# Weight sums moved into block attention, M into the placing gap, a router with stationary columns, and combining gathers inside the direct part

## The chip, the core and the metric

One core of a Trainium2 chip runs the whole kernel as one program. The metric is the device time of one execution in microseconds (us), as the median of several. The engines are TensorE (PE, with its weight loads as PEld), VectorE (DVE), ScalarE (ACT), GpSimd (POOL) and SyncE (SP), which issues the plain DMAs; POOL issues the indirect DMAs (gathers by a column of row numbers).

## The reference, cut to what matters

The model has four residual layers on x of 2048 rows by 512 (two sequences of 1024, 16 tiles of 128 rows). `_L0_attn_b_ref` is called on x of shape (2, 1024, 512), so its softmax runs over a sequence of 2 and its scores come down to the difference of two tokens.

```python
x = L0_attn_a_inputs
x = x + _L0_attn_a_ref(_layernorm(x), ...)      # convolution, then block attention, 16 heads
x = x + _L0_ffn_ref(_layernorm(x), ...)         # 16 experts, top 2
x = x + _L0_attn_b_ref(_layernorm(x), ...)      # 32 heads, 8 key/value groups
x = x + _L0_ffn_ref(_layernorm(x), ...)         # the same expert layer again

def _L0_ffn_ref(hid, gate_w, u, g, d):
    logits = x @ gate_w.T                        # 16 columns
    vals, idx = top_k(softmax(logits), 2); vals = vals / sum(vals)
    h = silu(x @ g.T) * (x @ u.T)                # 56 wide for each expert
    out = einsum('bei,hei,be->bh', h, d_r, w)    # w holds vals at the two chosen experts
```

## The kernel before, in words

The stages stand one after the other, each a block of its own; a block ends when all engines have reached its end.

`conv_stage` and `attention_a_stage` are the first layer. Block attention does 4 groups of 16 steps of four heads each. In a step DVE masks the scores and takes their maximum, ACT exponentiates, POOL divides by the sums (`normed`), PE turns the probabilities and multiplies them with the values.

`moe_stage` is the expert layer, run 0 after block attention and run 1 at the end. It has three parts.

1. *Routing*: for each of 16 tiles DVE normalises x, PE turns it (`turn`), ACT copies the turned tile, and PE multiplies it with the router's 16 columns (`router`: the turned tile stationary, 16 columns moving). `choose` on DVE takes the top two for every four tiles, and `rank` counts on PE. Then `placing` on DVE works out where every row goes, `invert` on PE turns that into row numbers, and `indices` finishes them. Meanwhile SP loads the experts' weights and stores the normalised rows, ACT splits the down weights into a high part (`high_down`) and POOL takes the low part (`low_down`).
2. *Slots*: 47 slots of 128 rows, each of one expert. POOL gathers the rows of a slot, PE turns them, multiplies with gate and up, later turns the hidden rows of four slots and multiplies with down; DVE evicts each result, and SP stores it to `y`. In run 0 POOL also does `head_sum` between the gathers, from slot 14 on: the sum over the four heads of a group of attention b's output weights (`wpT`, 1 MB for each of 8 groups, loaded by SP between the stores), kept in `wsum`.
3. *Combining*: POOL gathers for each tile the rows of its two experts from `y` (32 gathers, a ring of 8 buffers), and DVE adds each to x times its weight.

`attention_b_stage` is the third layer. Its `direct_part` does what doesn't depend on the softmax: DVE takes moments and normalises x, POOL takes the difference of the two sequences, PE turns all three, ACT and DVE split them into high and low. PE also makes M, the sum over the 8 groups of a value matrix times `wsum` (`share`, four products a group, between the transposes), and then x of both sequences times M, tile by tile; DVE adds the result to x. Its `head_part` does 8 groups of 8 units, each unit with queries, key products and output products.

Semaphores set the order; each engine's order is that in which its block is written. `product3` is a product of three matmuls with operands split into high and low parts.

Of the kernel before, what the change touches and what calls it, by code (L numbers as in the profile page):

```python
# [14 lines left out]
P = 128  # L15
# [287 lines left out]
def attention_a_stage(nc, psum, sem, x_sb, ident, qkvT, pre, entry, dram):  # L303
    with ExitStack() as ctx:
# [27 lines left out]

        score_ps = [psum[:, b, :] for b in (0, 1)]
# [19 lines left out]
        def _(act):  # L353
# [17 lines left out]
            def group(i, last):  # L371
                for u in range(STEPS + DRAIN):
# [37 lines left out]
                    if u in proj_at and not last:  # L410
                        q_out(i + 1, proj_at[u][2])

# [12 lines left out]
        def _(dve):  # L425
# [16 lines left out]
            def group(i, last):  # L442
                for u in range(STEPS + DRAIN + 1):
# [51 lines left out]
        def _(pool):  # L495
            pool.wait_ge(pre["in"], pre["total"])
            with pool.Fori(0, GROUPS) as i:

                xg = x_sb[:, ds(GT * i, GT), :]
# [112 lines left out]
RING = 8  # L612
QUADS = (SLOT_TILES + QUAD - 1) // QUAD
DOWN_CHUNKS = EXPERTS // 2
DOWN_USES = [(DOWN_CHUNKS - k + 2) // 3 for k in range(3)]
Y_USES = [(SLOT_TILES - k + 3) // 4 for k in range(4)]
X_OUTS = TILES // 4
X_USES = [(SLOT_TILES - k + RING - 1) // RING for k in range(RING)]
RING_USES = [n + PAIRS // RING for n in X_USES]


class Shared:

    def __init__(self, buf, sem, x_sb, dram):
# [4 lines left out]
        self.r_raw = buf("f_r_raw", [P, KT, EXPERTS])  # L629
        self.set, self.consts_in = sem("f_set"), sem("f_consts_in")  # L630
        self.used = {
            "hot_set": 1, "tables_in": 16, "var": TILES, "std": GROUPS, "xn": TILES, "turned": TILES, "xT": TILES,
            "logits": TILES, "lg": GROUPS, "both": GROUPS, "consts": 2, "ranked": 1, "vec": 0, "placed": 2, "hot": 3,
            "inverted": 1, "idx": 1, "ej": 1, "dlt": 1, "exped": 1, "wts": 1, "d_hi": DOWN_CHUNKS, "d_lo": DOWN_CHUNKS,
            "gu_in": 16, "wp_in": 16 * KVB, "wsum1": KVB, "wsum": KVB, "tr": SLOT_TILES, "xTs": SLOT_TILES, "gu": SLOT_TILES,
            "silu": QUADS, "mul": QUADS, "hi": QUADS, "lo": QUADS, "hTt": QUADS, "hTc": QUADS, "y": SLOT_TILES,
            "yo": SLOT_TILES, "y_added": PAIRS, "out": 0,
        }
        self.vec = 0
        self.sems = {n: sem("f_" + n) for n in self.used}  # L640
        self.d_in = [sem(f"f_d_in{k}") for k in range(len(DOWN_USES))]
        self.ring = [sem(f"f_ring{k}") for k in range(RING)]
        self.stored = [sem(f"f_stored{k}") for k in range(len(Y_USES))]
# [7 lines left out]


def moe_stage(nc, psum, sem, entry, ident, dram, run, out, wsum, wv_in):

    raw, x_sb = entry.raw, entry.x_sb
    xn_d, y_d = dram[f"xn{run}"], dram[f"y{run}"]
    XG, XT, YO, CHUNK, CHUNKS, RAWS = RING, 3, len(Y_USES), EXPERTS // DOWN_CHUNKS, DOWN_CHUNKS, len(DOWN_USES)
    PAIR = 2 * INTER
    HEADS_AT = 14
    STEPS_S = SLOT_TILES + 11  # L660
    with ExitStack() as ctx:  # L661
# [4 lines left out]
        down = buf("down", [PAIR, EXPERTS, 2, DM], F32R)  # L666
        xg = buf("xg", [P, XG, DM])
        xT = buf("xT", [P, XT, KT * P])
        yo = entry.xn
        stats = buf("stats", [P, TILES, 6])  # L670
        mv = buf("mv", [P, TILES, 2])
        std = buf("std", [P, TILES])
        rstd = buf("rstd", [P, TILES])
# [10 lines left out]
        pos = buf("pos", [P, 4, PAIRS])  # L684
        posi = buf("posi", [P, PAIRS], I32)
# [1119 lines left out]
```

## Time and profile before

| | us |
|---|---|
| median of 3 runs (lowest, highest) | 1422.13 (1421.99, 1423.39) |
| the profiled execution's own time | 1416.25 |
| its span | 1414.5 |
| PE, DVE, ACT, POOL busy | 1175.2, 769.9, 447.3, 427.4 |
| mean granted TensorE clock | 0.894 of full speed |

Times in the rows below are from the start of the span. Run 0 of the expert layer stands at 387 to 649, the direct part at 649 to 738, the head part at 738 to 1193, run 1 from 1193 to the end. A busy PE is an engine with a matmul under way, not one at its peak; in the rows a 32-bit matmul of 512 columns shows as two instructions.

### The profile page before, as it was taken

How to read it: one execution, taken by the hardware profiler on the slowest of the kernel's cores; microseconds unless marked ns; L12 is line 12 of the kernel's file. 1: busy time of each engine (PE TensorE's matmuls, PEld its weight loads, DVE VectorE, ACT ScalarE, POOL GpSimd, SP SyncE). 2: the span in 40 equal slices, each digit the busy share in tenths (PEclk: the TensorE clock that was granted, in tenths of full speed). 3: DMA queues.
4: the chain of work that ended last, by engine and by line, in shares of the span. 5: the costliest groups of instructions: out<-in, count | busy, mean ns of one | idle time of the engine just before them, and what ended most of it. 6: DMA issues, size and time to landing. Idle time of an engine off the chain costs nothing. (4 is left out here: it accounts for less than half of the span.)

```text
span 1414.5 us, 19981 instructions
## 1 busy us (share of the span) xinstructions
PE 1175.2 (83%) x6477; PEld 976.6 (69%) x6478; DVE 769.9 (54%) x1416; ACT 447.3 (32%) x1182; POOL 427.4 (30%) x355
## 2 busy tenths in 40 slices
PE   6998899999884957606999999999999997949930
PEld 5887777787683846503677888888888886939920
DVE  6303655656466323457526656665666568554554
ACT  3103879797732412101203121111211211424400
POOL 3001233333224665372101221221221200446335
PEclk9999999999955978957999999999999998559975
DMA  7000000000073665563002111221211102627658
GB/s 271 0 0 0 1 1 0 0 0 1 7 257 124 192 227 194 192 187 104 19 16 89 45 45 33 57 60 30 59 45 45 38 0 101 215 73 242 198 192 264
DMA packets 53947, 128.25 MB, mean 91 GB/s; under 512 B 9575, under 2 KB 9703, under 8 KB 52464
## 3 DMA queue, kind: packets, MB, share of 16 engines
q1 hardware_dynamic: 41232, 93.68, 19.9%
q0 software_dynamic: 12640, 33.58, 8.4%
q8 instruction: 45, 0.74, 0.2%
q14 instruction: 30, 0.25, 0.1%
HBM read 97.86 MB, written 37.22 MB: 96 GB/s over the span
## 5 line engine op out<-in xcount | busy, mean ns | idle before, releaser
L1602 DVE SCALAR_TENSOR_TENSOR x_sb<-psum,h_small,x_sb 128x512 f32<-128x512 f32 x256 | 191.6, 748 | 15.3
L504 POOL TENSOR_TENSOR a_prob<-a_prob,a_rsum 128x512 f32<-128x512 f32 x64 | 66.6, 1041 | 171.3 <-DVE a_rsum L459 171.3
L815 POOL DMA_INDIRECT f_xg<-xn,f_idx x94 | 94.5, 1005 | 76.1 <-DVE f_idx L992 36.3
L870 ACT ACTIVATE f_xT<-psum 128x512 f32<-128x512 f32 x94 | 56.1, 597 | 173.8 <-PE psum L1132 173.8
L1146 PE MATMUL psum<-f_gu,f_xT 128*128 x752 | 104.1, 284 | 0.5 <-issue 0.3
L64 PE MATMUL psum<-h_q_hi,b_xT_hi 128*128 128x512 f32 x256 | 101.3, 396 | 1.6 <-DVE h_q_lo L81 1.6
L1051 DVE COPY f_xn<-psum 128x512 f32<-128x512 f32 x94 | 64.0, 686 | 67.9 <-PE psum L1170 66.6
L66 PE MATMUL psum<-h_q_hi,b_xT_lo 128*128 128x512 f32 x256 | 99.9, 390 | 0.0
L65 PE MATMUL psum<-h_q_lo,b_xT_hi 128*128 128x512 f32 x256 | 99.9, 390 | 0.0
L395 ACT ACTIVATE a_prob<-a_prob,a_shift 128x128 f32<-128x128 f32 x256 | 99.3, 397 | 0.7 <-DVE a_shift L462 0.2
L1146 PEld LDWEIGHTS psum<-f_gu,f_xT 128*128 128x128 f32 x752 | 97.1, 202 | 2.3 <-issue 1.7
L1132 PE MATMUL psum<-ident,f_xg 128*128 128x128 f32 x376 | 62.8, 294 | 40.6 <-DMA f_xg<-xn,f_idx 40.5
L827 POOL DMA_INDIRECT f_xg<-y,f_posi x64 | 69.5, 1086 | 65.6 <-DMA y<-f_xn 46.6
L1132 PEld LDWEIGHTS psum<-ident,f_xg 128*128 128x128 f32 x376 | 50.2, 153 | 54.1 <-DMA f_xg<-xn,f_idx 44.4
L1589 DVE TENSOR_TENSOR wsum<-psum,wsum 128x512 f32<-128x512 f32 x64 | 44.3, 692 | 75.4 <-PE psum L66 75.4
L1068 DVE SCALAR_TENSOR_TENSOR x_sb<-f_xg,f_wts,x_sb 128x512 f32<-128x512 f32 x64 | 47.5, 753 | 55.8 <-DMA f_xg<-y,f_posi 55.8
L1363 PE MATMUL psum<-wsum,f_xn 128*128 128x512 f32 (+1 forms) x64 | 31.0, 633 | 55.7 <-PEq L661 55.7
L1541 ACT ACTIVATE h_small<-h_small 128x4 f32<-128x4 f32 x64 | 13.1, 204 | 199.0 <-DVE h_small L1591 199.0
L587 PE MATMUL psum<-a_probT,a_vo 128*128 128x128 f32 x512 | 70.1, 280 | 4.4 <-ACT a_probT L386 2.3
L81 POOL TENSOR_TENSOR h_kv_lo<-f_raw,h_kv_hi 128x512 fp32r<-128x512 f32 x14 | 17.8, 1292 | 172.6 <-ACT h_kv_hi L76 172.6
L587 PEld LDWEIGHTS psum<-a_probT,a_vo 128*128 128x128 f32 x512 | 62.3, 191 | 10.8 <-ACT a_probT L386 10.6
L1170 PE MATMUL psum<-f_down,f_hT 112*128 x188 | 66.4, 442 | 1.4 <-DVE f_hT L1045 1.4
(215 smaller groups left out, 2895.0 us busy)
## 6 DMA issues: line engine op xcount, KB each, us to landing
y<-f_xn SPq DMA_DIRECT2D x94, 256.0 KB, 3.1
f_raw<-in_wB SPq DMA_DIRECT2D x80, 256.0 KB, 2.7
xn<-f_xg SPq DMA_DIRECT2D x32, 256.0 KB, 7.3
f_raw<-in_wpT SPq DMA_DIRECT2D x8, 1024.0 KB, 6.0
f_gu<-in_gate_up SPq DMA_DIRECT2D x2, 3584.0 KB, 12.5
f_raw<-in_down SPq DMA_DIRECT2D x16, 448.0 KB, 5.0
out<-x_sb SPq DMA_DIRECT2D x8, 512.0 KB, 4.3
x_sb<-in_x SPq DMA_DIRECT2D x3, 1024.0 KB, 12.1
```

The costliest lines, as they stand in the source:

```text
L64: pe.matmul(out, w_hi, x_hi, start=first, stop=False)
L65: pe.matmul(out, w_hi, x_lo, start=False, stop=False)
L66: return pe.matmul(out, w_lo, x_hi, start=False, stop=last)
L395: act.activation(p, p, ACT.Exp, bias=shift[:, u % 2, m:m + 1], scale=SCALE_A, accum_out=sums[:, u % 2, m:m + 1]).then_inc(s["exp_done"], 1)
L504: pool.tensor_tensor(p, p, rsum[:, u % 2, :].unsqueeze(2).broadcast_to([P, HPS, P]), ALU.mult).then_inc(s["normed"], 1)
L587: ins = pe.matmul(out_ps[b % 2][:, 0:P], vo[:, t % 4, m * W:(m + 1) * W], probT[:, t % 2, m * P:(m + 1) * P], start=c == 0 and m == 0, sto ...
L815: pool.indirect_dma_start(out=xg[:, j % XG, :], out_offset=None, in_=xn_d, in_offset=bass.IndirectOffsetOnAxis(ap=idx[:, j:j + 1].bitcast( ...
L827: pool.indirect_dma_start(out=xg[:, n % XG, :], out_offset=None, in_=y_d, in_offset=bass.IndirectOffsetOnAxis(ap=posi[:, col:col + 1].bitc ...
L1132: ins = pe.transpose(xt_ps[j % 2][:, k * P:(k + 1) * P], xg[:, j % XG, k * P:(k + 1) * P], ident[:, :])
L1146: ins = pe.matmul(gu_ps[q % 2][:, j % QUAD, :], xT[:, j % XT, k * P:(k + 1) * P], gu[:, ds(expert[j], 1), k * PAIR:(k + 1) * PAIR].squeeze ...
L1170: ins = pe.matmul(y_ps[j % 3], hT[:, q % 2, cols], down[:, ds(expert[j], 1), a, :].squeeze(1), start=a == 0, stop=a == 1)
L1602: dve.scalar_tensor_tensor(xt, psum[:, 4 + r, :], prob[:, t % 2, r:r + 1], xt, ALU.mult, ALU.add).then_inc(s["o_added"], 1)
```

## The change

- **Weight sums.** `head_sum` moves from the slots of run 0 to POOL's stream of block attention, as three additions of 512 columns a group instead of one of 1024 and one of 512; the sums go to DRAM.
- **Ahead.** DVE takes the moments of the first 12 tiles, and normalises the first 4, in the last group of block attention; for run 1 it does the moments of 8 tiles and normalises 4 at the start of the head part. ACT takes the roots there.
- **Router.** The 16 columns are stationary and four turned tiles (512 columns) move: four products for four tiles instead of sixteen. The 16 rows of logits are then copied by ACT and turned back by PE.
- **Weights.** The gate and up weights come in four parts between the stores of the normalised rows. The down weights lie as a high part in partitions 0 to 63 and a low part in 64 to 127, so that the hidden rows are split after turning (ACT the high part, DVE the low part) and not before.
- **M.** The eight `share` calls go to run 0 of the expert layer: four between `rank` and `invert`, four behind `invert`. SP loads what they need after the down weights are split. ACT copies M to SBUF before the slots.
- **Direct part.** The combining of run 0 goes into the direct part, two tiles (one of each sequence) at a time: gather, combine, moments, root, normalise (now on ACT), difference, turn, split, product, add. POOL gathers two pairs ahead. Run 1 combines at its end as before.

```diff
@@ block attention
+        @block.sync
+            def load_heads(g):
+                if g:
+                    sp.wait_ge(entry.sums["wsum"], g)
+                sp.dma_start(wp[:, 0:QPG, :], dram["wpT"][g, :, :, :]).then_inc(entry.sums["wp_in"], 16)
...
                 for u in range(STEPS):
+                    if u % 2 == 0 and 2 <= u < 14:
+                        head_sum(2 * i + (u - 2) // 6, (u - 2) // 6, (u // 2 - 1) % 3, i)
                     pool.wait_ge(s["rsum_ready"], STEPS * i + u + 1)
...
+                    if last:
+                        if u < GT * AHEAD_GROUPS[0]:
+                            entry.stat(dve, u)
+                        elif u == GT * AHEAD_GROUPS[0]:
+                            entry.moments(dve, 0, AHEAD_GROUPS[0])
+                        elif u == STEPS + 2:
+                            entry.reciprocal(dve, 0, 0, AHEAD_GROUPS[0])
+                        elif STEPS + 3 <= u < STEPS + 3 + GT:
+                            entry.norm(dve, u - STEPS - 3)
@@ moe_stage, SP
+            def load_M(g):
+                if g < GT:
+                    sp.wait_ge(*at("turned", g + 1))
+                    sp.wait_ge(*stored(g % STORES, g // STORES + 1))
+                else:
+                    sp.wait_ge(*at("M_done", g - GT + 1))
+                sp.dma_start(raw[:, g % GT, :], dram["wsum"][:, g, :]).then_inc(entry.m_in[g % GT], 16)
+                sp.dma_start(xn0[:, g % GT, :], dram["wv"][:, g, :]).then_inc(entry.m_in[g % GT], 16)
...
+            if M is not None:
+                sp.wait_ge(*at("d_lo", DOWN_CHUNKS))
+                for g in range(KVB):
+                    load_M(g)
@@ moe_stage, PE
-            def router(t):
-                pe.wait_ge(*at("xT", t + 1))
-                for k in range(KT):
-                    ins = pe.matmul(lg_ps[t // GT % 2][:, t % GT, :], xT[:, t % XT, k * P:(k + 1) * P], entry.r_raw[:, k, :],
-                                    start=k == 0, stop=k == KT - 1)
+            def router(g):
+                pe.wait_ge(*at("xT", GT * (g + 1)))
+                if g:
+                    pe.wait_ge(*at("lgT_out", g))
+                for k in range(KT):
+                    ins = pe.matmul(lgT_ps, entry.r_raw[:, k, :], xT[:, g % 2, k, :], start=k == 0, stop=k == KT - 1)
@@ moe_stage, PE, behind the last rank
+            if M is not None:
+                pe.wait_ge(*at("lg", GROUPS))
+                for g in range(M_EARLY):
+                    share(g)
             invert()
+            if M is not None:
+                for g in range(M_EARLY, KVB):
+                    share(g)
@@ direct_part, POOL
+            gather(0)
+            gather(1)
+            for t in range(ST):
+                if t + 2 < ST:
+                    gather(t + 2)
+                diff(t)
@@ direct_part, ACT
+            for t in range(ST + 1):
+                if t < ST:
+                    root(t)
+                if t:
+                    high(t - 1)
+                if t < ST:
+                    norm(t)
@@ direct_part, DVE
+            for t in range(ST + 2):
+                if t < ST:
+                    combine(t)
+                    moments(t)
+                if 1 <= t <= ST:
+                    low(t - 1)
+                if t < ST:
+                    scales(t)
+                if t >= 2:
+                    add(t - 2)
@@ direct_part, PE
+            for t in range(ST + 1):
+                if t < ST:
+                    turn(t)
+                if t:
+                    result(t - 1)
```

`gather(t)` is four indirect DMAs, each waiting for the buffer eight gathers back to be added; `combine(t)` is four additions to x; `norm(t)` two activations; `result(t)` 24 matmuls.

PE at the end of the routing of run 0, before: `L1086` are the last products of the router, `L1097` and `L1099` are `rank`, `L1108` is `invert`, `L1132` turns the first gathered slots.

```order
L1078 MATMUL psum<-ident,f_xg 128x128 x4
L1086 MATMUL psum<-f_r_raw,f_xT 128x16 x8
L1097 MATMUL psum<-f_both,f_before 128x64
L1099 MATMUL psum<-f_both,f_ones 128x128
L1108 MATMUL psum<-f_xg 128x96 x32
L1132 MATMUL psum<-ident,f_xg 128x128 x12
```

The same place of the changed kernel: `L1165` turns, `L1173` is the router, `L1181` turns the logits back, `L1208` is `share`, `L1201` is `invert`, `L1242` turns the first slots.

```order
L1165 MATMUL psum<-ident,f_xg 128x128 x16
L1181 MATMUL psum<-ident,f_lgT 128x16 x4
L1173 MATMUL psum<-f_xT,f_r_raw 16x512 x4
L1208 MATMUL psum<-f_raw,f_xn 128x512 x16
L1201 MATMUL psum<-f_xT 128x96 x32
L1208 MATMUL psum<-f_raw,f_xn 128x512 x16
L1242 MATMUL psum<-ident,f_xg 128x128 x12
```

Sixteen matmuls of 512 columns now stand ahead of `invert` and sixteen behind it, where nothing stood.

POOL from the combining of run 0 through the direct part, before: `L827` are the combining gathers, `L1266` are the differences.

```order
L827 DMA f_xg<-y,f_posi 128x512 x32
L661 UNCONDITIONAL_BRANCH
L1260 UNCONDITIONAL_BRANCH
L1262 MEMSET m_zero 128x512
L1266 TENSOR_TENSOR m_xn<-m_xn 128x512 x4
```

POOL in the direct part of the changed kernel: `L675` are the gathers, `L1359` the differences.

```order
L675 DMA m_yg<-y,f_posi 128x512 x12
L1359 TENSOR_TENSOR m_xn<-m_xn 128x512
L675 DMA m_yg<-y,f_posi 128x512 x4
L1359 TENSOR_TENSOR m_xn<-m_xn 128x512
L675 DMA m_yg<-y,f_posi 128x512 x4
```

Each difference now stands behind four gathers.

DVE in the direct part of the changed kernel, one full round of its loop: `L682` combines, `L1424` to `L1427` are the moments, `L81` takes the low parts of the pair before, `L1432` and `L1434` are `scales`, `L1447` adds the result of two pairs before.

```order
L682 SCALAR_TENSOR_TENSOR x_sb<-m_yg,f_wts,x_sb 128x512 x4
L1424 BN_STATS f_stats<-x_sb 128x6 x2
L1426 BN_AGGR f_mv<-f_stats 128x2
L1427 BN_AGGR f_mv<-f_stats 128x2
L81 TENSOR_TENSOR m_x0T_lo<-psum,m_x0T_hi 128x4x128
L81 TENSOR_TENSOR b_xT_lo<-psum,b_xT_hi 128x4x128
L81 TENSOR_TENSOR b_dT_lo<-psum,b_dT_hi 128x4x128
L1432 RECIPROCAL f_rstd<-f_std 128x2
L1434 SCALAR_TENSOR_TENSOR m_nbias<-f_mv,f_rstd 128x2
L1447 TENSOR_TENSOR x_sb<-x_sb,psum 128x512 x2
```

Before, the 32 additions stood ahead of the direct part and the 16 of the result behind its last low part; now they stand in each round.

## Rows read from the trace of the kernel before

**Rows 1.** Stretches: length, busy us of PE, PEld, DVE, ACT, POOL; PEclk, DMA, GB/s

```profile
458.00:594.00 136.00, 103.21 (x705) 92.04 (x705) 48.92 (x83) 36.88 (x72) 73.31 (x61) 0.86 0.61 200
594.00:649.00 55.00, 0.14 (x1) 0.17 (x1) 24.29 (x34) 0.17 (x1) 35.46 (x33) 0.51 0.62 176
738.00:1193.00 455.00, 449.53 (x1984) 366.90 (x1984) 291.83 (x410) 85.19 (x194) 89.12 (x70) 1.00 0.15 44
1265.00:1360.00 95.00, 91.47 (x702) 83.85 (x701) 46.43 (x83) 36.88 (x72) 43.68 (x44) 0.99 0.66 210
```

**Rows 2.** Waits of PE and of POOL, 460 to 590: us in total, times, longest

```profile
PE psum L1132 <- DMA f_xg<-xn,f_idx: 29.6, 5, 9.4
POOL f_raw L801 <- DMA f_raw<-in_wpT: 34.1, 7, 8.3
```

**Rows 3.** Timeline of run 0: start, length, engine; start, first gate product, last evictions

```profile
386.95 2.47 DVE L909 BATCH_NORM_STATS2 f_stats<-x_sb 128x6 f32<-128x512 f32 x4 [0.55 <-PEq L304]
...
462.02 2.04 PE L1146 MATMUL psum<-f_gu,f_xT 128*128 x8
...
592.31 1.88 DVE L1051 COPY f_xn<-psum 128x512 f32<-128x512 f32 x3 [0.31 <-PE psum L1170]
```

**Rows 4.** Timeline of run 1: placing begins, its longest step, first gate product, last evictions

```profile
1243.82 0.17 DVE L954 TENSOR_SCALAR f_count<-psum 128x16 f32<-128x16 f32 x1 [0.47 <-PE psum L1099]
...
1251.91 4.42 DVE L980 TENSOR_TENSOR f_xg<-f_tables,f_pos 128x4096 bf16<-128x4096 f32 x1
...
1267.33 1.29 PE L1146 MATMUL psum<-f_gu,f_xT 128*128 x8
...
1357.33 1.89 DVE L1051 COPY f_xn<-psum 128x512 f32<-128x512 f32 x3 [0.30 <-PE psum L1170]
```

**Rows 5.** Combining gathers (ns least, median, most), POOL's drain, combining and direct part of run 0

```profile
L827 POOL DMA_INDIRECT f_xg<-y,f_posi  x64: 994/1000/1453, 597.3 to 1405.0; - x64
...
L661 POOLq DRAIN  x2: 12096/12986/13877, 634.7 to 1401.7; - x2
...
602.50 2.08 DVE L1068 SCALAR_TENSOR_TENSOR x_sb<-f_xg,f_wts,x_sb 128x512 f32<-128x512 f32 x3 [8.30 <-DMA f_xg<-y,f_posi]
...
734.54 0.69 DVE L1355 TENSOR_TENSOR x_sb<-x_sb,psum 128x512 f32<-128x512 f32 x1 [2.03 <-PE psum L66]
...
737.26 0.69 DVE L1355 TENSOR_TENSOR x_sb<-x_sb,psum 128x512 f32<-128x512 f32 x1 [2.03 <-PE psum L66]
```

**Rows 6.** Pieces of the direct part, timeline and groups (busy us, mean ns of one)

```profile
662.22 1.27 POOL L1266 TENSOR_TENSOR m_xn<-m_xn 128x512 f32<-128x512 f32 x1 [3.02 <-DVE m_xn L1324]
663.86 2.46 DVE L1300 BATCH_NORM_STATS2 m_stats<-x_sb 128x6 f32<-128x512 f32 x4
665.28 1.47 PE L1379 MATMUL psum<-ident,m_xn 128*128 128x128 f32 x12
666.59 3.60 PE L1363 MATMUL psum<-wsum,f_xn 128*128 128x512 f32 x8
...
L76 ACT ACTIVATE b_dT_hi<-psum 128x512 fp32r<-128x512 f32 (+1 forms) x8 | 4.8, 601 | 0.1
```

**Rows 7.** Granted clock (PEclk), columns as in rows 1

```profile
649.00:653.00 4.00, 4.00 (x5) 1.68 (x6) 4.00 (x7) 1.11 (x1) 0.35 (x1) 0.50 0.75 222
654.00:658.00 4.00, 4.00 (x10) 1.66 (x9) 3.45 (x11) 0.30 (x1) 1.56 (x2) 1.00 0.28 89
1200.00:1240.00 40.00, 40.00 (x200) 39.58 (x199) 23.28 (x84) 18.01 (x27) 16.37 (x7) 0.50 0.73 237
```

**Rows 8.** Groups of the routing of run 1 (busy us, mean ns of one, idle before)

```profile
L81 POOL TENSOR_TENSOR f_down<-f_raw,f_down 112x1024 fp32r<-112x1024 f32 x8 | 18.9, 2371 | 30.3 <-ACT f_down L76 30.2
...
L76 ACT ACTIVATE f_down<-f_raw 112x1024 fp32r<-112x1024 f32 x8 | 8.4, 1054 | 2.5 <-DMA f_raw<-in_down 2.5
```

**Rows 9.** Block attention: a stretch of the last group, and POOL's step (page)

```profile
350.00:360.00 10.00, 9.81 (x79) 7.66 (x78) 4.27 (x12) 9.65 (x40) 3.17 (x4) 1.00 0.01 2
...
L504 POOL TENSOR_TENSOR a_prob<-a_prob,a_rsum 128x512 f32<-128x512 f32 x64 | 66.6, 1041 | 171.3 <-DVE a_rsum L459 171.3
```

More of the change, by code:

```diff
@@ new lines, in after, with stat, moments, root @@
+    def after(self, dve):
+        dve.wait_ge(self.sems["vec"], self.vec)
+    def stat(self, dve, t):
+        self.mark(dve.bn_stats(self.stats[:, t, :], self.x_sb[:, t, :]))
+    def moments(self, dve, lo, hi):
+        self.after(dve)
+        for t in range(GT * lo, GT * hi):
+            ins = dve.bn_aggr(self.mv[:, t, :], self.stats[:, t, :])
+            if t == GT * hi - 1:
+                ins.then_inc(self.sems["var"], 1)
+            else:
+                self.mark(ins)
+    def root(self, act, run, lo, hi):
+        act.wait_ge(*self.at(run, "var", 2 if lo else 1))
+        cols = slice(GT * lo, GT * hi)
+        act.activation(self.std[:, cols], self.mv[:, cols, 1], ACT.Sqrt, bias=self.eps[:, 0:1]).then_inc(self.sems["std"], 1)
@@ L783, in _ @@
-            if out is not None:
+                sp.dma_start(y_d[j * P:(j + 1) * P, :], yo[:, j % STORES, :]).then_inc(entry.stored[j % STORES], 16)
+            if out is None:
+                for k in range(STORES):
+                    sp.wait_ge(*stored(k, X_STORES + Y_STORES[k]))
+            else:
                 out_tiles = out.rearrange("(t p) n -> p t n", p=P)
@@ L861, in _ @@
+                if t == 3:
+                    entry.root(act, run, AHEAD, GROUPS)
+                if t % GT == 1 and t > GT:
+                    logits(t // GT - 1)
+            logits(GROUPS - 1)
+            for c in range((TILES - 4) // 2, DOWN_CHUNKS):
+                high_down(c)
             act.wait_ge(*at("dlt", 1))
             act.activation(wts[:, 1, :], wts[:, 0, :], ACT.Exp).then_inc(s["exped"], 1)
-            act.wait_ge(*at("logits", TILES))
+            if M is not None:
+                act.wait_ge(*at("M_done", KVB))
+                for c in range(KT):
+                    act.activation(M[:, c, :], M_ps[c], ACT.Copy).then_inc(s["M"], 1)
@@ new lines, in norm, with high @@
+            def norm(t):
+                act.wait_ge(s["nbias"], t + 1)
+                if t >= 2:
+                    act.wait_ge(s["turned"], 3 * t - 3)
+                    act.wait_ge(s["dx"], t - 1)
+                for a in range(SEQS):
+                    at = t + ST * a
+                    act.activation(xn[:, t % 2, a, :], x_sb[:, at, :], ACT.Identity, bias=nbias[:, at:at + 1],
+                                   scale=rstd[:, at:at + 1]).then_inc(s["xn"], 1)
+            def high(t):
@@ L1313, in _ @@
[L1313 to L1325 removed]
+            at = [0]
@@ L1342, in _, with add @@
-            moments(1)
-            reciprocal(1)
-            with dve.Fori(2, ST // 2) as j:
-                norm(2 * j, 0, False)
-                low(2 * j - 1)
-                norm(2 * j + 1, 1, False)
-                low(2 * j)
-            low(ST - 1)
+            def add(t):
+                for a in range(SEQS):
+                    n = SEQS * t + a
+                    dve.wait_ge(s["y_done"], n + 1)
+                    dve.tensor_tensor(x_sb[:, t + ST * a, :], x_sb[:, t + ST * a, :], y_ps[n % Y_BANKS],
+                                      ALU.add).then_inc(s["y_added"], 1)
@@ L1367, in unit, with turn @@
-            def unit(t, k, first):
-                if not first:
-                    share(t, k)
+            def turn(t):
                 for a in range(3):
@@ L1621, in _ @@
                     low_values(0, 0)
+            for t in range(GT * AHEAD_GROUPS[1]):
+                entry.stat(dve, t)
+            entry.moments(dve, 0, AHEAD_GROUPS[1])
+            entry.reciprocal(dve, 1, 0, AHEAD_GROUPS[1])
+            for t in range(GT):
+                entry.norm(dve, t)
             groups(dve, group)
```

687 lines of the change are left out of this document (337 added, 350 removed).

## The prediction, made before the changed kernel was run

> **What bounds the kernel now.** I first read the busy time and clock by stretches. In the head part PE is busy 449.5 of 455 us and DVE 291.8, so it is PE's. The slots of run 1 are PE's too, 91.5 of 95 us. The same slots in run 0 take 136 us with PE busy 103.2, and the 55 us after them have no PE work, only DVE 24.3 and POOL 35.5 [rows 1]. Next the waits: in the slots of run 0 PE waits 29.6 us for gathered rows, and POOL, which issues those gathers, waits 34.1 us for the `wpT` loads that its head sums need [rows 2]. Then I took marks from the timeline. Run 0 starts at 386.95, its first gate product is at 462.02 (75.1 us later), its last eviction ends at 594.2 (132.2 us on) [rows 3]; in run 1 that last piece runs from 1267.33 to 1359.2, 91.9 us [rows 4]. The direct part ends at 737.95 [rows 5], 143.8 us after the last eviction of run 0. So there are 40 us lost in slots, 55 us of bare combining, and a routing that is slow on a half clock: PE shows busy 40 of 40 us and a granted clock of 0.50 [rows 7].
>
> **The sum, stage by stage,** is made against the profiled execution: span 1414.5, own time 1416.25; the median of the runs is 1422.13, 5.9 us above. I take the saving off the median.
>
> *Block attention.* POOL gets 24 additions of 512 columns, each about 1.3 us by the difference in the direct part [rows 6], in 64 steps where it is idle 171.3 us, 2.7 a step, before its 1.04 us of work [rows 9]. They fit, and what POOL hands on is needed three steps later. DVE's twelve statistics at 0.61 [rows 6] fall in the last group, where ACT is busy 9.65 and DVE 4.27 of 10 us [rows 9]; that gives cover. Bounds 0 and +5 (7.4 us of statistics with a third of them hidden); I take +1.5.
>
> *Routing of run 0.* Four tiles are ready and PE starts at once. A group costs ACT four copies at 0.6 [rows 6] and, from the second on, two high parts at 1.05 [rows 8] and a copy of the logits at 0.6. Then come four products, which are eight instructions; such ones took 3.60 us with their tail on the full clock [rows 6], 3.4 in a row. From the first copy to the last product that is 5.1 + 3.4, less overlap 8.05 us a group, since the products wait for the group's last copy. First group 6.4, three more 24.2, then logits, `choose` and `rank` 4.2: placing begins at 34.8. In run 1 of before it begins 50.6 us after the start (1193.2 to 1243.82) [rows 4]. Placing's bits are done 12.5 us later (1243.82 to 1256.33) [rows 4], at 47.4. But now M stands in the way. Its loads wait for the last low part: ACT's last two high parts after the logits and POOL's 2.37 [rows 8], with the DMA queue full until about 32, give 36, landed 39.5. Four shares are 13.7 us on the full clock, and since PE has idled some 2.2 more for the cold start: they end at 55.6, 8.2 after placing. `invert` to 57.2, four more shares to 70.9, ACT's four copies of M, two slots: first gate product at 73.8 against 75.1. Term -1.3. So the gap does not hold M: what is free there is about 12 us and M needs 29; the rest is paid by what the faster router gained.
>
> *Slots of run 0.* No head sums, so POOL is free and the gathers are eight ahead. I give them run 1's 91.9, less 1 for a clock that is already high: -41. One thing is new, ACT's high part and DVE's low part behind each other between turning and the down products, 1.4 us, where one eviction of 0.7 stood; PE has 1.8 us of other products in between. Cover is thin (0.3 us); if it is gone it costs 12 times 0.5 = 6 in each run. I take 0.
>
> *Combining and direct part.* From the last eviction to the first gather 3.1 us stay (the stores land). Before, POOL's drain, begun at 634.7 and 13.9 us long, kept the block open until 648.6 [rows 5]; now POOL's gathers in both blocks end long before the block. For the new loop I add up each engine for a pair. DVE: combine 4 x 0.69 = 2.8 [rows 5], moments 1.2 + 0.3 [rows 6], low parts 3 x 0.68 = 2.0, scales 0.4, additions 2 x 0.69 = 1.4 [rows 5]: 8.1 us. PE: 1.5 of turning [rows 6] and two results at 2.72 (734.54 to 737.26) [rows 5]: 6.9. POOL: four gathers at 1.0 + 0.3 and a difference 1.3: 6.5; in the combining of before they came at 1.47 each, 7.2. ACT: 0.3 + 1.8 + 1.2 = 3.3. DVE is the longest, so 8.1 us a pair if latencies are hidden. Followed through: the first gather lands at 5.2 (597.3 to 602.50) [rows 5], pair 0 is combined at 10; POOL gives the difference of pair 0 only at 17, behind twelve gathers; the eight gathers after it set pairs 2 and 3, combined at 20.2 and 30; from there DVE's 8.1. The scales of the last pair are out at 66.5, its low parts at 71.3, the last two pairs of results end at 81.4 because PE turns pair 7 before it multiplies pair 6. So 3.1 + 82 = 85 against 143.8: -58.8. The M products alone were 27.3 us of PE there.
>
> *Head part.* DVE gets 7.8 us of statistics and norms at its start. PE has two units of queries, an output product and the next keys (some 13 us) before it needs that, and DVE has 36% free to catch up: +0.5, bounds 0 and 6.
>
> *Routing of run 1.* As in run 0 but eight statistics, and cold at first: placing at 38.6 instead of 50.6. -12. Combining at the end is unchanged.
>
> Sum: 1.5 - 1.3 - 41 - 58.8 + 0.5 - 12 = -111.1: span 1303.4, own time 1305, **median 1311**.
>
> **A rule weighed.** The full clock in the router is the least sure step. Rows show: 5 long instructions of 512 columns in 4 us and the clock was 1.00 right after; 200 short ones in 40 us, busy throughout, and it stayed 0.50 [rows 7]. The new router is of the long kind, and the rest of its group (turns) is of the short kind. The Trainium skill (TensorE: Matmul & The Clock Gate, What's actually happening) says that the clock follows how busy PE has been; taken as the busy time of the profile it would have had 1200 to 1240 at the full clock, and the change would gain nothing from the clock; the trace disagrees with that reading, and by it my router terms would be some 10 us smaller.
>
> **Rivals.**
> - *The router stays cold* in both runs (1.2 GHz): products 6.8 a group and turns 3.7, period 12.5: placing at 49 to 53 in each. Run 1 gains -2 to +3 instead of -12, run 0 is 13 later: +25, 1336. For it: it is 16 columns wide where the long products of rows 7 are 128, and between bursts ACT's copies leave PE idle for 3 us. Against: rows 7.
> - *The latency loop of the direct part.* Low parts of pair t wait for norm (1.3), difference (1.3), turn (0.5) and high (0.7), 3.8 us after the scales. I hide that behind the next combine; if the difference stands behind gathers that are late, it is bare: 8 x 3.8 = +30, 1341. Half of it is the likelier form: 1326.
> - *M's loads are late.* Every us shifts the first gate product one for one; with the DMA queue at 350 GB/s instead of 400 it is +3, with a further queue behind the weights +10: 1321.
> - *Slower than before.* It needs 111 us, and only the direct part can hold it: POOL's gathers run while DVE works on two SBUF operands. The least of 64 took 994 ns, the most 1453 [rows 5]. Break-even is a direct part of 193 us, 21 a pair, a gather of 4.8 us on POOL. The Trainium skill (DMA: Bandwidth & Descriptors, SWDGE vs HWDGE vs iDMA) has GpSimd's descriptor writing held off while DVE runs its two-port mode; the most here is 1.45 times the median, and DVE's normalising, the op that might run so, leaves the direct part.
> - *The change doesn't do what it says*: M in the gap costs what it saves. It saves 27.3 in the direct part and costs 13 in run 0; should all 29 be bare, +16, 1327.
>
> **Numbers.** The likeliest case 0.55. Cold router 0.13, latency loop 0.13, M late or bare 0.10, better than the sum (slots and placing faster, shares cheaper: down to 1297) 0.06, slower than before 0.03. The range 1298 to 1340 leaves out both ends of these, and contains the likeliest case's own 1300 to 1322. Differences under 0.2% (2.8 us) can't be told from none in this kernel. Faster 0.96, same 0.01, slower 0.03.
>
> **What would show it.** Router products at about 0.43 us an instruction and a clock of 1.00 from the second group on; placing some 35 and 39 us after the start of the runs; the first half of M ending after placing, `invert` waiting for it; no wait of PE for gathers in the slots of run 0 and 91 us from first gate product to last eviction; in the direct part DVE busy about 8 us of each pair's 8.1 and the part 80 to 86 us long. The prediction is wrong if the clock stays at 0.50 there, if DVE waits for ACT's high parts in each round, or if the down products wait for DVE's low part.

## The result, and the profile after

The changed kernel takes 1375.41 us (median of 4 runs, 1374.6 to 1379.21) beside 1422.06 for the kernel before on the same chip: ratio 0.9678, 95% interval 0.9657 to 0.9698. It is faster, but by 46.7 us, not by 111, and lies above the range of 1298 to 1340. The span of the profiled execution is 1374.0; the forecast's was 1303.4. So 70.6 us have to be found. Against the median the miss is less, 64.4 us (1375.4 for 1311): the profiled execution before lay 5.9 us below its median and this one lies at it, so some 6 of the 70.6 us are the difference between two executions and not the change's.

The stretches below are cut at the prediction's own marks: run 0's start, its first gate product, its last eviction, the end of the direct part, and the same for run 1. Columns as in [rows 1].

```profile
0.00:388.86 388.86, 357.27 (x2240) 288.12 (x2240) 201.06 (x419) 229.29 (x749) 125.66 (x109) 0.99 0.15 52
388.86:473.99 85.13, 65.46 (x240) 30.15 (x241) 44.50 (x115) 23.57 (x40) 29.15 (x19) 0.84 0.65 221
473.99:585.70 111.71, 109.91 (x693) 84.73 (x693) 44.71 (x71) 38.47 (x70) 36.90 (x37) 0.94 0.50 165
585.70:683.50 97.80, 65.26 (x288) 51.15 (x288) 69.10 (x125) 30.10 (x53) 45.18 (x40) 0.80 0.35 103
683.50:1140.80 457.30, 451.41 (x1984) 367.98 (x1985) 299.26 (x433) 85.17 (x195) 89.31 (x71) 1.00 0.16 44
1140.80:1207.10 66.30, 33.19 (x176) 17.15 (x177) 46.35 (x123) 22.49 (x36) 24.03 (x15) 0.78 0.56 201
1207.10:1318.25 111.15, 108.72 (x694) 83.48 (x693) 44.75 (x71) 39.02 (x70) 41.70 (x42) 0.96 0.55 178
1318.25:1374.00 55.75, 0.00 (x0) 0.00 (x0) 23.70 (x32) 0.00 (x0) 35.55 (x32) 0.50 0.74 231
```

| stretch | before | forecast | after | missed by |
|---|---|---|---|---|
| up to the start of run 0 | 387.0 | 388.5 | 388.9 | 0.4 |
| run 0 start to first gate product | 75.1 | 73.8 | 85.1 | 11.3 |
| slots of run 0 | 132.2 | 91 | 111.7 | 20.7 |
| last eviction to end of direct part | 143.8 | 85 | 97.8 | 12.8 |
| to the start of run 1 | 455.3 | 455.8 | 457.3 | 1.5 |
| run 1 start to first gate product | 74.1 | 62.1 | 66.3 | 4.2 |
| slots of run 1 | 91.9 | 91.9 | 111.1 | 19.2 |
| last eviction to the end | 55.3 | 55.3 | 55.8 | 0.5 |

The largest two misses are the slots, and they are alike in both runs. In run 1, which the forecast left at 91.9 [rows 4], little differs: the layout of the down weights, the split of the hidden rows and the two down products. PE is busy 108.7 of 111.2 us, so nobody starves it; but weight loads (PEld) are busy 7.5 us of 10 there, and 8.8 before [rows 1]. PE's timeline in a slot (start, length), first before, then in the changed kernel:

```profile
1301.13 0.71 PE L1170 MATMUL psum<-f_down,f_hT 112*128 x2
1301.68 0.60 PE L1132 MATMUL psum<-ident,f_xg 128*128 128x128 f32 x4
...
1302.93 0.71 PE L1170 MATMUL psum<-f_down,f_hT 112*128 x2
```

```profile
499.06 1.04 PE L1257 MATMUL psum<-f_gu,f_xT 128*128 x8
499.88 0.47 PE L1282 MATMUL psum<-f_down,f_hT_hi 128*128 x1
500.28 0.50 PE L1283 MATMUL psum<-f_down,f_hT_lo 56*128 x1
500.71 0.66 PE L1242 MATMUL psum<-ident,f_xg 128*128 128x128 f32 x4
501.20 1.04 PE L1257 MATMUL psum<-f_gu,f_xT 128*128 x8
...
581.33 0.79 PE L1283 MATMUL psum<-f_down,f_hT_lo 56*128 x1
582.05 0.79 PE L1282 MATMUL psum<-f_down,f_hT_hi 128*128 x1
```

In `56*128` the first number is the rows of the product, its height in the array. From the first down product to the turn behind the second it is 0.83 us (499.88 to 500.71); the two products before, with 112 rows each, took 0.55. A slot's period is 2.14 us (499.06 to 501.20), before 1.80. The down products of the last slots stand back to back 0.72 apart, at half the clock; before, it stayed full there. The two stretches, columns as in [rows 1], first before (the end of run 1), then changed (the end of run 0):

```profile
1347.00:1357.00 10.00, 8.63 (x54) 6.70 (x53) 7.46 (x14) 1.89 (x5) 0.00 (x0) 1.00 0.53 196
```

```profile
578.00:588.00 10.00, 6.91 (x12) 2.83 (x12) 3.82 (x6) 0.49 (x1) 0.00 (x0) 0.50 0.48 184
```

### The profile page after: what moved, and what is told of

Its sections match the earlier page's. It is cut to its first block and busy times, and to the rows that moved or that the text cites. A ratio compares the mean times of both kernels' runs of the same rounds, so it can differ in the third digit from the quotient of the medians.

```text
span 1374.0 us, 19393 instructions
## 1 busy us (share of the span) xinstructions
PE 1191.2 (87%) x6314; PEld 922.8 (67%) x6314; DVE 773.4 (56%) x1386; ACT 468.1 (34%) x1212; POOL 427.5 (31%) x362
## 5 line engine op out<-in xcount | busy, mean ns | idle before, releaser
L1257 PE MATMUL psum<-f_gu,f_xT 128*128 x752 | 100.6, 278 | 0.7 <-issue 0.6
L991 ACT ACTIVATE f_xT<-psum 128x512 f32<-128x512 f32 x94 | 55.8, 598 | 119.1 <-PE psum L1242 119.1
L1257 PEld LDWEIGHTS psum<-f_gu,f_xT 128*128 128x128 f32 x752 | 93.2, 195 | 2.2 <-issue 2.1
L1686 DVE TENSOR_TENSOR spare<-psum,spare 128x512 f32<-128x512 f32 x64 | 44.3, 692 | 72.6 <-PE psum L66 72.6
L1140 DVE COPY f_yo<-psum 128x512 f32<-128x512 f32 x94 | 62.2, 681 | 28.6 <-PE psum L1283 28.4
L1242 PE MATMUL psum<-ident,f_xg 128*128 128x128 f32 x376 | 62.2, 290 | 7.8 <-DMA f_xg<-xn,f_idx 5.9
L81 DVE TENSOR_TENSOR f_hT_lo<-psum,f_hT_hi 56x512 fp32r<-56x512 f32 (+1 forms) x24 | 16.1, 672 | 87.4 <-PE psum L1283 70.1
L64 PE MATMUL psum<-c_xnT_hi,c_w_hi 128*128 128x512 f32 x144 | 58.3, 405 | 2.7 <-DVE c_xnT_lo L81 2.7
L1242 PEld LDWEIGHTS psum<-ident,f_xg 128*128 128x128 f32 x376 | 41.6, 144 | 27.4 <-issue 20.7
L81 POOL TENSOR_TENSOR h_kv_lo<-f_raw,h_kv_hi 128x512 fp32r<-128x512 f32 x14 | 17.8, 1292 | 134.2 <-ACT h_kv_hi L76 134.2
L66 PE MATMUL psum<-c_xnT_hi,c_w_lo 128*128 128x512 f32 x144 | 57.6, 400 | 0.0
L65 PE MATMUL psum<-c_xnT_lo,c_w_hi 128*128 128x512 f32 x144 | 57.3, 398 | 0.0
```

What stands on the lines that cost most here:

```text
L64: pe.matmul(out, w_hi, x_hi, start=first, stop=False)
L65: pe.matmul(out, w_hi, x_lo, start=False, stop=False)
L66: return pe.matmul(out, w_lo, x_hi, start=False, stop=last)
L991: act.activation(xTs[:, j % XT, :], xt_ps[j % 2], ACT.Copy).then_inc(s["xTs"], 1)
L1140: dve.tensor_copy(yo[:, j % STORES, :], y_ps[j % 3]).then_inc(s["yo"], 1)
L1242: ins = pe.transpose(xt_ps[j % 2][:, k * P:(k + 1) * P], xg[:, j % RING, k * P:(k + 1) * P], ident[:, :])
```

## Experiments

Unless said otherwise an experiment stands on the first one's fix. Single executions are given by their profiled span; 1343.1 is the span to compare with. The four executions of that fix have spans of 1341.8 to 1344.7, so a difference of 3 us between two spans proves little; where one matters, the stretch itself is given, counted from the start of its run of the expert layer.

**One height for both down products.**

```diff
-        hT_lo = buf("hT_lo", [INTER, 2, QUAD * P], F32R)
+        hT_lo = buf("hT_lo", [P, 2, QUAD * P], F32R)
-                take_lo(dve, hT_lo[:, q % 2, 0:n], hT_ps[0:INTER, 0:n], hT_hi[0:INTER, q % 2, 0:n])
+                take_lo(dve, hT_lo[:, q % 2, 0:n], hT_ps[:, 0:n], hT_hi[:, q % 2, 0:n])
-                pe.matmul(y_ps[j % 3], hT_lo[:, q % 2, cols], down[0:INTER, ds(expert[j], 1), :].squeeze(1),
+                pe.matmul(y_ps[j % 3], hT_lo[:, q % 2, cols], weights,
```

> Only the second down product changes: low part of all 128 turned rows against all 128 rows of the weights, instead of 56 rows against 56. Columns and instruction count are the same. Theory A (an instruction that uses another height of the array than its neighbour starts about 0.2 us late, because its weights are not loaded beside the running product): a down product falls from 0.42 to about 0.23 us apart, each run's slots from 111.7 and 111.1 to about 95, the kernel gains 31 to 36 us, to about 1342. Rival B (the chain turn, high part, low part is bare): no gain, since the chain is the same length. Rival C (the slots are slow because the clock drops at their end): gain under 8 us, and the clock is 0.50 there again.

1345.06 us, ratio to before 0.9462 (0.9446 to 0.9478): 30.4 us less than the changed kernel. Slots 96.6 and 96.3 us. That is a little under what was expected (31 to 36 us, slots of 95).

```profile
509.53 0.48 PE L1282 MATMUL psum<-f_down,f_hT_hi 128*128 x1
509.85 0.40 PE L1283 MATMUL psum<-f_down,f_hT_lo 128*128 x1
510.08 0.60 PE L1242 MATMUL psum<-ident,f_xg 128*128 128x128 f32 x4
...
563.26 0.50 PE L1282 MATMUL psum<-f_down,f_hT_hi 128*128 x1 [1.03 <-DVE f_hT_lo L81]
```

0.55 us for both instead of 0.83, with 72 more rows multiplied, and a slot's period is 1.80 again (508.72 to 510.52). Rival B falls, for the chain of splits is as long as it was. The gain is three quarters of the 39.9 us that the slots missed. Of the 30.0 us that the two slot parts lose here, 23.4 lie between the first and the last gate product, where the clock was full for nearly all of the time in both kernels; that part is the height's. The other 6.6 lie behind the last gate product, where C has a share too: the clock there is 1.00 again (563 to 570), though PE stands 1.03 us for the low part.

Theory A also names a mechanism, and the weight loads show it. First the changed kernel, then 128 rows:

```profile
500.28 0.18 PEld L1283 LDWEIGHTS psum<-f_down,f_hT_lo 56*128 56x128 f32 x1 [0.24 <-issue]
```

```profile
509.61 0.19 PEld L1283 LDWEIGHTS psum<-f_down,f_hT_lo 128*128 128x128 f32 x1
```

With 56 rows the load begins with its own product (both at 500.28) and not while the one before it runs. With 128 rows it begins at 509.61, 0.24 us ahead of its product at 509.85.

**Which changes of height cost.** Three kernels on the changed one: both products on 56 rows; the products of two slots grouped as high, high, low, low; and 72 rows instead of 56.

```diff
-                pe.matmul(y_ps[j % 3], hT_hi[:, q % 2, cols], weights, start=True, stop=False)
+                pe.matmul(y_ps[j % 3], hT_hi[0:INTER, q % 2, cols], down[0:INTER, ds(expert[j], 1), :].squeeze(1), start=True, stop=False)
```

> Both down products use 56 rows (leaves out the product of the high hidden part with the low weights). A, if it is the change of height that costs: two changes a slot as before, so the second product of a pair starts 0.21 to 0.24 us after the first, and each of the two changes still costs 0.2: the slots may gain at most 0.2 us a slot where two changes become less bare, in all 0 to 10 us. If a product of 56 rows is slow by itself, the two are 0.42 apart and the slots are as long as now or longer, by up to 0.2 us a slot.

```diff
-                if 0 <= u - 9 < SLOT_TILES:
-                    project(u - 9)
+                if 0 <= u - 9 < SLOT_TILES and ((u - 9) % 2 or u - 9 == SLOT_TILES - 1):
+                    pair_j = [u - 10, u - 9] if (u - 9) % 2 else [u - 9]
+                    for part in range(2):
+                        for j in pair_j:
+                            project(j, part)
```

> The down products of two slots are issued together: high, high, low, low. Same work, half the changes between 128 and 56 rows. A: 2 x 0.2 us less for each pair of slots, 9 us a run, 15 to 19 us in all. If the 56 rows product is slow by itself: no gain.

```diff
+LOW_ROWS = 72
...
-        hT_lo = buf("hT_lo", [INTER, 2, QUAD * P], F32R)
+        hT_lo = buf("hT_lo", [LOW_ROWS, 2, QUAD * P], F32R)
...
-                pe.matmul(y_ps[j % 3], hT_lo[:, q % 2, cols], down[0:INTER, ds(expert[j], 1), :].squeeze(1),
+                pe.matmul(y_ps[j % 3], hT_lo[:, q % 2, cols], down[0:LOW_ROWS, ds(expert[j], 1), :].squeeze(1),
```

> The second down product has 72 rows instead of 56. Before the change both had 112 rows between products of 128 and started 0.24 apart, so not every difference of rows costs. If 65 to 128 rows count as one height: as with 128 rows, gain of 31 to 36 us. If every change of the row count costs: no gain.

Against the span of 1374.0 they give 1364.6, 1351.2 and 1345.8; both slot parts together give back 6.8, 22.1 and 30.3 us, where 128 rows gave 30.0. PE's timeline of the three, in that order:

```profile
504.76 1.04 PE L1257 MATMUL psum<-f_gu,f_xT 128*128 x8
505.73 0.50 PE L1282 MATMUL psum<-f_down,f_hT_hi 56*128 x1
506.07 0.39 PE L1283 MATMUL psum<-f_down,f_hT_lo 56*128 x1
506.40 0.66 PE L1242 MATMUL psum<-ident,f_xg 128*128 128x128 f32 x4
506.89 1.04 PE L1257 MATMUL psum<-f_gu,f_xT 128*128 x8
```

```profile
507.78 0.71 PE L1283 MATMUL psum<-f_down,f_hT_hi 128*128 x2
508.42 0.73 PE L1285 MATMUL psum<-f_down,f_hT_lo 56*128 x2
509.08 0.66 PE L1242 MATMUL psum<-ident,f_xg 128*128 128x128 f32 x4
```

```profile
507.82 0.48 PE L1283 MATMUL psum<-f_down,f_hT_hi 128*128 x1
508.13 0.40 PE L1284 MATMUL psum<-f_down,f_hT_lo 72*128 x1
508.37 0.39 PE L1243 MATMUL psum<-ident,f_xg 128*128 128x128 f32 x2
```

With both on 56 rows the slot's period is 2.13 us (504.76 to 506.89), as long as with one: two changes a slot either way, now ahead of the first product and behind the second, where the weight loads again begin with their own products (505.73 and 506.40). Between the two products of 56 rows the load is 0.23 us ahead (505.84 for 506.07), so a product of 56 rows is not slow by itself. Grouped, four products take 1.30 us instead of twice 0.83, and four slots 8.27 instead of 8.98 us; before they took 7.62. So half the changes are gone and with them half the cost. Over whole slot parts it gave more than half, and more than the 15 to 19 us expected; that excess was not looked into. 72 rows behave as 128 do.

So the price is 0.14 us for each change between 56 rows and more by the two products alone (0.83 to 0.55), and 0.17 by the slot's period (2.14 to 1.80). The edge lies between 56 and 72; 112 beside 128 cost nothing before. The Trainium skill (TensorEngine Tiling (Array Packing), Key Properties) says that changing the tiling mode drains the TensorE. The traces fit a drain at each change of height, with the price above; that these products are in different modes no run here shows.

The clock in the last down products follows the same order: 0.50 and 0.54 in the two runs of the changed kernel, 0.55 and 0.72 with both on 56 rows, 0.87 and 1.00 grouped, 1.00 with 72 and with 128. Why it falls was not settled.

**High parts ahead of the root in the direct part.**

```diff
             for t in range(ST + 1):
-                if t < ST:
-                    root(t)
                 if t:
                     high(t - 1)
                 if t < ST:
+                    root(t)
                     norm(t)
```

> On top of the 128 rows. Direct part: ScalarE makes the high parts of pair t-1 before the root of pair t instead of behind it. Theory: in the 9.7 us of a pair VectorE stands 0.85 us for a high part that is queued behind the root, so the seven pairs give back 5 to 7 us in the direct part alone. Rival: VectorE then waits for the root instead (it is now behind three high parts), no gain.

Span 1337.2, 5.9 less; the direct part (last eviction to its end) 94.4 instead of 98.2. First VectorE in the changed kernel, then in this one:

```profile
640.40 3.74 DVE L682 SCALAR_TENSOR_TENSOR x_sb<-m_yg,f_wts,x_sb 128x512 f32<-128x512 f32 x4
...
646.59 0.69 DVE L81 TENSOR_TENSOR m_x0T_lo<-psum,m_x0T_hi 128x512 fp32r<-128x512 f32 x1 [0.85 <-ACT m_x0T_hi L76]
...
649.86 3.74 DVE L682 SCALAR_TENSOR_TENSOR x_sb<-m_yg,f_wts,x_sb 128x512 f32<-128x512 f32 x4
```

```profile
627.64 0.15 DVE L1426 BATCH_NORM_AGGREGATE f_mv<-f_stats 128x2 f32<-128x6 f32 x1
627.71 0.66 DVE L81 TENSOR_TENSOR m_x0T_lo<-psum,m_x0T_hi 128x512 fp32r<-128x512 f32 x1
```

The stand of 0.85 us a pair is gone. The theory holds for the place, but the direct part gains 3.8 us and not 5 to 7; the other 2 lie in small differences elsewhere, of a size that executions of one kernel show too.

**No difference on GpSimd.**

```diff
-                pool.tensor_tensor(xn[:, k, DX, :], xn[:, k, XN0, :], xn[:, k, XN1, :], ALU.subtract).then_inc(s["dx"], 1)
+                pool.memset(xn[:, k, DX, :], 0.0).then_inc(s["dx"], 1)
```

> On top of the 128 rows. The difference of each pair on GpSimd (two tensors read, 1.27 us) becomes a memset of the same tile: leaves out the difference. Theory: one of VectorE's four additions of a pair takes 1.75 instead of 0.74 us because the difference runs beside it; with a memset all four take 0.74, the pair 8.7 instead of 9.7 us, gain 5 to 8 us in the direct part. Rival: the long one is due to the gathers' descriptors, it stays.

This leaves out the difference. Span 1338.2; direct part 91.9 instead of 98.2, as expected. VectorE's additions of the combining, ns least, median, most, over part of the direct part: first with the 128 rows alone, then here.

```profile
L682 DVE SCALAR_TENSOR_TENSOR x_sb<-m_yg,f_wts,x_sb x12: 737/742/1756, 625.9 to 647.8; 128x512 f32<-128x512 f32 x12
```

```profile
L682 DVE SCALAR_TENSOR_TENSOR x_sb<-m_yg,f_wts,x_sb x12: 743/746/747, 622.8 to 642.3; 128x512 f32<-128x512 f32 x12
```

The addition of 1.75 us is gone, and the gathers that still run beside the others are harmless: with them the slowest of the twelve takes 747 ns.

**No low parts on GpSimd in the routing.**

```diff
-                take_lo(pool, part, raws[HALF:P, c % RAWS, :, :], part).then_inc(s["d_lo"], 1)
+                pool.memset(part.bitcast(F32), 0.0).then_inc(s["d_lo"], 1)
```

> On top of the 128 rows. GpSimd's low parts of the down weights (two tensors read, 2.35 us each) are replaced by a memset of the same half: leaves out the low weights. Theory: the small VectorE steps of the choice that take 1 to 2.4 us instead of 0.2 to 0.4 (four to six of them a run) are held by GpSimd's two-input operation; they fall to 0.2 to 0.4, placing begins 3 to 6 us earlier in each run, and M's loads with it. Rival: they are slow for another reason (DMA traffic, the memory): they stay at 1 to 2.4 us.

This leaves out the low half of the down weights. Span 1331.0, 12.1 less. Counted from the start of run 0, placing begins at 38.9 instead of 45.9 and the first gate product comes at 76.5 instead of 84.9; in run 1 placing begins 2.7 us earlier, a little less than the 3 to 6 expected. The last choice of run 0 in the changed kernel, with GpSimd's two operations beside it, and VectorE's here:

```profile
429.12 4.64 POOL L81 TENSOR_TENSOR f_down<-f_raw,f_down 64x1024 fp32r<-64x1024 f32 x2 [6.42 <-ACT f_down L76]
...
430.02 1.47 DVE L1045 CAST f_idf<-f_ids 128x8 f32<-128x8 uint32 x1
431.52 2.45 DVE L1048 TENSOR_TENSOR f_one<-f_tables,f_idf 128x64 f32<-128x64 f32 x2
```

```profile
426.52 1.01 DVE L1045 CAST f_idf<-f_ids 128x8 f32<-128x8 uint32 x1
427.56 0.36 DVE L1048 TENSOR_TENSOR f_one<-f_tables,f_idf 128x64 f32<-128x64 f32 x2
```

The two-input step falls to 0.36 for both; the cast still takes 1.01 while two memsets of 0.95 us run. The memset is also shorter than the subtraction (0.95 against 2.35), so the pieces of the down weights pass sooner and M's loads with them; the gain is not the hold's alone. The hold is not only on small steps: in the changed kernel four normalisings took 6.00 us at 410.25, beside subtractions from 410.22 to 415.05, where four took 1.92 at 394.77 with GpSimd idle. The Trainium skill (SBUF — State Buffer, SBUF: two separate sides) says that VectorE and GpSimd share a pair of ports under a lock, which the one that starts first keeps for its whole instruction, and that a VectorE operation with two SBUF inputs comes under it only against a GpSimd operation that reads SBUF. Both experiments agree: the additions and the two-input step are short again once GpSimd only writes.

**Weights' loads behind the stores.**

```diff
-                if t % 4 == 3:
-                    load_weights(t // 4)
...
+            for k in range(WEIGHT_PARTS):
+                load_weights(k)
```

> On top of the 128 rows. The four loads of gate and up weights are issued after all stores of normalised tiles instead of between them. Theory: VectorE's stand of 4.3 us (run 0) and 3.3 us (run 1) before the last four normalised tiles is a store queued behind weights; it goes, placing begins 4 to 6 us earlier in each run, gain 7 to 12 us if the weights still land before the first gate product. Rival: the low parts of the down weights set the pace, no gain.

Span 1345.2, and no gain of 7 to 12 us. In run 0 VectorE still stands for stores (2.1, 1.0 and 0.5 us where it was 4.3 in one piece), and placing begins 2.3 us later: the first router group met a clock of half speed (6.47 us instead of 3.61) and shifted all behind it. Without that shift it would be about even. In run 1 placing begins 1.6 us earlier, where 4 to 6 were expected. So the stand is worth little.

**M's loads into an idle buffer.**

```diff
-    M_EARLY = KVB // 2
+    M_EARLY = 5
...
-                sp.dma_start(raw[:, g % GT, :], dram["wsum"][:, g, :]).then_inc(entry.m_in[g % GT], 16)
+                sp.dma_start(yo[:, g % GT, :], dram["wsum"][:, g, :]).then_inc(entry.m_in[g % GT], 16)
...
-                sp.wait_ge(*at("d_lo", DOWN_CHUNKS))
...
+                share(0)
             rank(GROUPS - 1)
```

> On top of the 128 rows. M's column loads land in the eviction buffer, which is idle then, so they no longer wait for the last low part of the down weights; one share stands ahead of the last rank products and four more behind them. Theory: the shares of run 0 start at about 429 instead of 438, the first gate product comes 8 to 11 us earlier, nothing else moves. Rival: the transfers land no earlier because the queue is full of weights until 422, or the share ahead of the ranks delays placing: 0 to 4 us.

Span 1329.9, 13.2 less. M's first load and first share in the changed kernel, then the first share here:

```profile
433.91 0.33 SPq L884 DMA_DIRECT2D f_raw<-wsum  x1
...
438.21 16.68 PE L1208 MATMUL psum<-f_raw,f_xn 128*128 128x512 f32 x32 [3.55 <-DMA f_xn<-in_wv]
```

```profile
428.23 5.20 PE L1207 MATMUL psum<-f_yo,f_xn 128*128 128x512 f32 x8 [3.15 <-DMA f_xn<-in_wv]
```

There the load is issued once the last low part is done (429.12 and 4.64 us long, so 433.8) and PE waits for it. From the start of run 0 the first share now comes at 38.3 us instead of 49.4, and the first gate product at 73.1 instead of 84.9, though placing begins only 2.2 us earlier. So in the changed kernel it was M's loads, not placing, that set the first gate product.

One thing more can be read from it. The fourth router group follows the ranks without a stand and takes 3.61 us; in the changed kernel it came behind one of 1.63 us and took 6.27. First here, then there:

```profile
419.81 0.45 PE L1191 MATMUL psum<-f_both,f_ones 128*128 128x192 bf16 x4
420.38 3.61 PE L1172 MATMUL psum<-f_xT,f_r_raw 128*16 128x512 f32 x8
```

```profile
420.48 0.24 PE L1190 MATMUL psum<-f_both,f_before 128*128 128x64 bf16 x1 [1.63 <-DVE f_both L1050]
...
421.20 6.27 PE L1173 MATMUL psum<-f_xT,f_r_raw 128*16 128x512 f32 x8
```

**M cut to one share.**

```diff
-                for g in range(KVB):
-                    load_M(g)
+                load_M(0)
```

> On top of the 128 rows, where the first gate product comes at 473.6. M is only its first column share (leaves out seven eighths of the product). It prices M in the placing gap: the prediction put 13 us of M's 29 bare in run 0. Theory: the same in size, since all of M lies ahead of the gate products once placing is done at 449: first gate product at 458 to 461, gain 13 to 15. Rival (M lies in a gap): gain under 5.

This leaves out seven of M's eight shares, with their waits and products. From the start of run 0 the first gate product comes at 68.3 instead of 84.9: M costs 16.6 us bare in run 0, and the span (1326.5) is 16.6 less too. Expected were 13 to 15.

**All together.** The edits of 128 rows, high parts ahead of the root and M's loads into an idle buffer, and the low parts of the last two pieces on VectorE behind the routing:

```diff
-            for c in range(DOWN_CHUNKS):
+            for c in range(DOWN_CHUNKS - 2):
                 pool.wait_ge(*at("d_hi", c + 1))
...
             weights()
+            for c in range(DOWN_CHUNKS - 2, DOWN_CHUNKS):
+                dve.wait_ge(*at("d_hi", c + 1))
+                part = down[HALF:P, CHUNK * c:CHUNK * (c + 1), :]
+                take_lo(dve, part, raws[HALF:P, c % RAWS, :, :], part).then_inc(s["d_lo"], 1)
```

> All that the runs so far point to: 128 rows in both down products, M's loads into the idle eviction buffer with one share ahead of the last ranks, high parts ahead of the root, and the low parts of the last two pieces of the down weights on VectorE behind the routing, where it is idle, instead of on GpSimd during the last choice. Theory: 1345.1 less 6 (high first), 13 (M early) and 3 in each run (the last choice no longer held): 1320, between 1317 and 1324. Rival: the low parts on VectorE delay the first eviction or the gathers and nothing is won beyond 1326.

1326.9 us, ratio to before 0.932 (0.930 to 0.934), faster than both kernels. This is of five executions (1323.8 to 1328.5); a sixth took 4745.82 us, for a reason that was not looked into, and is not counted. It is 7 us above the 1320 expected and about where the rival put it (nothing beyond 1326), but not for the rival's reason: the first gate product is not late (72.2 us after the start of run 0, 73.1 with M's loads early). In run 0 the last choice is no longer held, and since GpSimd does nothing at all in that stretch, this shows what the hold had cost there: the cast takes 0.17 us (430.02: 1.47) and the two-input steps 0.36 (2.45). But its ranks now queue behind the share that was put ahead of them:

```profile
428.32 3.67 PE L1212 MATMUL psum<-f_yo,f_xn 128*128 128x512 f32 x8 [0.80 <-DMA f_xn<-in_wv]
431.83 0.19 PE L1194 MATMUL psum<-f_both,f_before 128*128 128x64 bf16 x1
...
432.22 0.18 DVE L1054 TENSOR_SCALAR f_count<-psum 128x16 f32<-128x16 f32 x1 [2.32 <-PE psum L1196]
```

VectorE waits 2.32 us for them, so of 3 us in run 0 less than 1 is won. In run 1 placing begins 41.0 us after the start (1108.4 to 1149.4) instead of 42.9, again less than 3.

## Where the prediction was wrong, step by step

- **Slots, the step that failed.** Their terms were 91 and 91.9, with the split of the hidden rows as the only new thing, taken at 0. What was missed is in the diff: the second product has 56 rows and changes the array's height twice a slot. The prediction has no term for that and weighed no rival like it. One height gives back 29.9 us in both runs together, most of it by the changes themselves, some of the last by the clock of the last slots. The split itself cost little: 1.0 us of PE's waits in run 0, so the rival that was named came out at a sixth of its price. Of the 10 us left (96.6 and 96.3), the split holds up the last slots by 1.03 and 0.57 us; the rest is open.
- **Routing of run 0.** Two steps failed. Placing was forecast 34.8 us after the start and began at 45.9. Without GpSimd's low parts it begins at 38.9, so 7.0 of the 11.1 us go with them, mostly, as the lengths of its steps tell, by holding VectorE; the others are stands for stores, and router groups of 5.30 and 6.27 us, at a granted clock of 0.68 and 0.56. VectorE's step of 2.3 us was there in the trace before (2.32 at 431.30) and hidden, since VectorE then waited for PE all the same; I priced only what PE and ACT did. The other step is M's loads, the third rival: they wait for the last low part, forecast done at 36 and done at 44.9, and the first share came at 49.4, not 39.5. These 9.9 us are nearly all of the 11.3 by which the first gate product is late. M bare was put at 13 and costs 16.6. (The working has a slip of 0.2: 39.5, 13.7 and 2.2 make 55.4, not 55.6.)
- **Routing of run 1.** 42.7 us to placing (1140.8 to 1183.5), not 38.6; without the low parts it is 2.7 less. One router group of four took 5.30 us.
- **Direct part.** The step was right that VectorE is the longest and the gathers run beside it, and wrong in size: 9.5 to 10.3 us a pair once the loop runs (8.5 in one), not 8.1. The addition held by the difference costs 1.0, the stand behind the root 0.85. The second is a small form of the rival latency loop; the forecast had ACT's root ahead of its high parts and did not follow VectorE past it.
- **The router on the full clock** came mostly as said: 3.61 us a group in two groups of four in run 0 and in three of four in run 1, with a granted clock of 1.00 from 1151 to 1176. The rival that it stays cold falls, but the clock is not safe there.
- **Block attention, head part, combining at the end**: within 1.5 us each. **Slower than before** by gathers held off: no gather took above 1.52 us on GpSimd.

The five misses (20.7, 19.2, 12.8, 11.3 and 4.2) make 68.2 of the 70.6 us. The largest, the slots, is shown by experiment for three quarters; the rest of it is not explained.

## What to carry to other kernels

When an edit changes the number of rows of a product, look at its neighbours: keep all products of a stream on one side of the edge (here between 56 and 72 rows), even if rows of no use are multiplied. When a change speeds up the engine that set the pace, price the others' rows anew as they stand in the trace before, stretched steps included, for what was hidden becomes the bound. Put GpSimd's operations on tensors where VectorE is idle.

## What the runs showed of the hardware

- A change between 56 rows and 72 or more costs TensorE 0.14 to 0.17 us at full clock, and the weights of the product behind it are loaded with it and not ahead of it (500.28 for 500.28, against 509.61 for 509.85 between equal heights). 72, 112 and 128 rows stand beside 128 at no such price.
- A 0.2 us step of VectorE on SBUF took up to 2.3 us beside GpSimd's subtraction of 2.35 us; an addition of 0.74 took 1.75 beside one of 1.27; four normalisings of 1.92 us took 6.00. Beside memsets only a cast was held, to 1.0 us. Gathers issued by GpSimd did no such thing: with them alone beside it an addition took 747 ns at most.
- The same eight router products took 3.61 us at a granted clock of 1.00 and up to 6.27 in the same routing (0.56 over 421.2 to 427.4). A stand of 1.63 us of PE was ahead of the slow group, but one of 1.79 us also ahead of a fast one (394.40, 3.61 us), so the stand alone does not tell which it will be.
